# Thought stage of a four-layer model: wide products in four 32-column groups, gates placed between the steps, mix summed in PSUM

## The diff under test

The hidden product is turned round: the 8 rows (padded to 32 columns) are stationary and 256 weight columns move, and four such products, one for each quarter of the hidden width, write to four groups of 32 PSUM partitions. The gelu then works on 128 x 256. Two transposes and a copy turn it, the second product runs as eight products in the same four groups, a copy brings the four partial sums to SBUF, and a product with a 0/1 matrix `select` adds them. Only two of the eight gate products remain ahead of the chain; the other six stand between the products of the first three steps, with their sigmoids and the making of z in the same order on ScalarE. The 8-row normalisation has two fused operations in place of three. In the mix, z is added on TensorE by a product with the identity into the PSUM bank that takes the turned message, and statistics and normalisation read the bank. Two small inputs are loaded more.

```diff
@@ -2254,7 +2254,9 @@
-def thought_stage(core, w_in, gate_w_in, rows_in, columns_in, wide_rows_in, steps=4, hidden=1024, eps=1e-6):
+def thought_stage(core, w_in, gate_w_in, rows_in, columns_in, wide_rows_in, hidden_bias_in, select_in, steps=4, hidden=1024, eps=1e-6):
...
@@ -2262,21 +2264,26 @@
-    HB = hidden // P
+    HB, GROUP = hidden // P, 32
+    GROUPS = P // GROUP
+    PER = hidden // GROUPS
+    assert PER == C
...
-        columns = st.sb("columns", [P, HB + 2 * KT])
+        columns = st.sb("columns", [P, 2 * KT])
+        hidden_bias, select = st.sb("hidden_bias", [P, PER]), st.sb("select", [P, B])
...
-        current_t, act_in, acted = st.sb("current_t", [P, KT, B]), st.sb("act_in", [P, HB, B]), st.sb("acted", [P, HB, B])
+        current_t, act_in, acted = st.sb("current_t", [P, KT, GROUP]), st.sb("act_in", [P, PER]), st.sb("acted", [P, PER])
+        acted_t, parts = st.sb("acted_t", [P, PER]), st.sb("parts", [P, C])
...
-        ROUNDS = 3 + steps
-        t_bank, wide_bank, row_bank = bank[4], bank[5], bank[6]
+        up_done, turned, turned_ready = st.sem("up_done"), st.sem("turned"), st.sem("turned_ready")
+        parts_done, parts_ready, blank_ready = st.sem("parts_done"), st.sem("parts_ready"), st.sem("blank_ready")
+        LOADS = 16 * 6
+        t_bank, wide_bank, row_bank, turned_bank, sum_bank = bank[4], bank[5], bank[6], bank[7], bank[3]
...
-            (t[:], source, loaded) for t, source in ((rows, rows_in), (columns, columns_in), (w, w_in), (wide_rows, wide_rows_in))])
+            (t[:], source, loaded) for t, source in ((rows, rows_in), (columns, columns_in), (w, w_in), (hidden_bias, hidden_bias_in),
+                                                          (select, select_in), (wide_rows, wide_rows_in))])
...
@@ -2337,25 +2347,22 @@
             def _(pe):
                 pe.wait_ge(gate_low, 1)
 
-                def gates(i):
-                    for par in range(2):
-                        b = 2 * i + par
-                        need(pe, gate_ready, b - 1)
-                        for c in range(KT):
-                            n = 0
-                            for kt in range(KT):
-                                for a, m in ((0, 0), (0, 1), (1, 0)):
-                                    z = (core.norm_t_high, core.norm_t_low)[m]
-                                    ins = nc.tensor.matmul(bank[par][:, c * S:(c + 1) * S], gate_w[a][:, kt, c * P:(c + 1) * P],
-                                                           z[:, kt, bass.ds(b * S, S)], start=(n == 0), stop=(n == 5))
-                                    n += 1
-                        ins.then_inc(gate_done, 1)
+                def gates(b):
+                    need(pe, gate_ready, b - 1)
+                    for c in range(KT):
+                        n = 0
+                        for kt in range(KT):
+                            for a, m in ((0, 0), (0, 1), (1, 0)):
+                                z = (core.norm_t_high, core.norm_t_low)[m]
+                                ins = nc.tensor.matmul(bank[b % 2][:, c * S:(c + 1) * S], gate_w[a][:, kt, c * P:(c + 1) * P],
+                                                       z[:, kt, b * S:(b + 1) * S], start=(n == 0), stop=(n == 5))
+                                n += 1
+                    ins.then_inc(gate_done, 1)
 
                 gates(0)
-                with pe.Fori(1, PAIRS) as i:
-                    gates(i)
-                pe.wait_ge(loaded, 64)
+                gates(1)
+                pe.wait_ge(loaded, LOADS)
+                pe.wait_ge(blank_ready, 1)
...
@@ -2365,68 +2372,92 @@
                     ins.then_inc(current_t_done, 1)
-                def by_rows(at, operands, count):
-                    for kt in range(count):
-                        ins = nc.tensor.matmul(row_bank[0:B, 0:C], operands[:, kt, :], w[:, at + kt * C:at + (kt + 1) * C],
-                                               start=(kt == 0), stop=(kt == count - 1))
-                    ins.then_inc(product_done, 1)
-                def by_columns(at, width):
-                    for c in range(width // P):
+                def up():
+                    for kt in range(KT):
+                        for g in range(GROUPS):
+                            at = D1 + kt * hidden + g * PER
+                            ins = nc.tensor.matmul(wide_bank[g * GROUP:(g + 1) * GROUP, 0:PER], current_t[:, kt, :], w[:, at:at + PER],
+                                                   start=(kt == 0), stop=(kt == KT - 1))
+                    ins.then_inc(up_done, 1)
+                def down(n):
+                    pe.wait_ge(acted_ready, n + 1)
+                    for j in range(PER // P):
+                        ins = nc.tensor.transpose(turned_bank[:, j * P:(j + 1) * P], acted[:, j * P:(j + 1) * P], core.ident[:])
+                    ins.then_inc(turned, 1)
+                    pe.wait_ge(turned_ready, n + 1)
+                    for j in range(PER // P):
+                        for g in range(GROUPS):
+                            at = D2 + (g * (PER // P) + j) * C
+                            ins = nc.tensor.matmul(row_bank[g * GROUP:(g + 1) * GROUP, 0:C], acted_t[:, j * P + g * GROUP:j * P + (g + 1) * GROUP],
+                                                   w[:, at:at + C], start=(j == 0), stop=(j == PER // P - 1))
+                    ins.then_inc(parts_done, 1)
+                    pe.wait_ge(parts_ready, n + 1)
+                    nc.tensor.matmul(sum_bank[0:B, 0:C], select[:], parts[:], start=True, stop=True).then_inc(product_done, 1)
+                transpose_current(0)
+                for kt in range(KT):
+                    ins = nc.tensor.matmul(sum_bank[0:B, 0:C], current_t[:, kt, 0:B], w[:, AGG + kt * C:AGG + (kt + 1) * C],
+                                           start=(kt == 0), stop=(kt == KT - 1))
+                ins.then_inc(product_done, 1)
+                for n in range(steps):
+                    if 2 * n + 2 < B:
+                        gates(2 * n + 2)
+                    transpose_current(1 + n)
+                    up()
+                    if 2 * n + 3 < B:
+                        gates(2 * n + 3)
+                    down(n)
+                transpose_current(1 + steps)
+                for c in range(KT):
+                    for kt in range(KT):
+                        at = BC + kt * C + c * P
+                        ins = nc.tensor.matmul(wide_bank[:, c * B:(c + 1) * B], w[:, at:at + P], current_t[:, kt, 0:B],
+                                               start=(kt == 0), stop=(kt == KT - 1))
+                ins.then_inc(product_done, 1)
+                pe.wait_ge(z_ready, B)
+                for b in range(B):
+                    pe.wait_ge(sent_ready, b + 1)
+                    need(pe, z_normed, b - AHEAD + 1)
+                    for t in range(QT):
+                        nc.tensor.matmul(bank[b % AHEAD][:, t * C:(t + 1) * C], core.ident[:], z[:, b * QT + t, :], start=True, stop=False)
                         for kt in range(KT):
-                            ins = nc.tensor.matmul(wide_bank[:, c * B:(c + 1) * B],
-                                                   w[:, at + kt * width + c * P:at + kt * width + (c + 1) * P],
-                                                   current_t[:, kt, :], start=(kt == 0), stop=(kt == KT - 1))
-                    ins.then_inc(product_done, 1)
-                transpose_current(0)
-                by_rows(AGG, current_t, KT)
-                for n in range(steps):
-                    transpose_current(1 + n)
-                    by_columns(D1, hidden)
-                    pe.wait_ge(acted_ready, n + 1)
-                    by_rows(D2, acted, HB)
-                transpose_current(1 + steps)
-                by_columns(BC, C)
-                def back(i):
-                    for par in range(AHEAD):
-                        b = AHEAD * i + par
-                        pe.wait_ge(sent_ready, b + 1)
-                        need(pe, mixed_ready, b - AHEAD + 1)
-                        for t in range(QT):
-                            for kt in range(KT):
-                                ins = nc.tensor.transpose(bank[par][:, t * C + kt * P:t * C + (kt + 1) * P],
-                                                          sent[par][:, kt, t * P:(t + 1) * P], core.ident[:])
-                        ins.then_inc(sent_t_done, 1)
-                back(0)
-                with pe.Fori(1, B // AHEAD) as i:
-                    back(i)
+                            ins = nc.tensor.matmul(bank[b % AHEAD][:, t * C + kt * P:t * C + (kt + 1) * P],
+                                                   sent[b % AHEAD][:, kt, t * P:(t + 1) * P], core.ident[:], start=False, stop=(kt == KT - 1))
+                    ins.then_inc(sent_t_done, 1)
...
-                act.wait_ge(loaded, 64)
-                with act.Fori(0, PAIRS) as i:
-                    for par in range(2):
```

(81 more changed lines are left out.)

## What the kernel has to compute

```python
x_norm = layer_norm(x, in_gamma, in_beta)            # x: (8, 256, 256)
thought = x_norm[:, -1, :] @ agg_w + agg_b           # (8, 256)
for _ in range(4):
    t = layer_norm(thought, pn_gamma, pn_beta)
    t = gelu(t @ d1_w + d1_b)                        # (8, 1024)
    thought = thought + (t @ d2_w + d2_b)
broadcast = (thought @ bc_w + bc_b)[:, None, :]
gate = sigmoid(x @ gate_w + gate_b)                  # (8, 256, 256)
out = layer_norm(x + gate * broadcast, out_gamma, out_beta)
```

## Where the time went without the edit

| stretch | what runs | length | TensorE | VectorE | ScalarE | GpSimd | clock |
|---|---|---|---|---|---|---|---|
| 915.0 to 935.0 | normalise, transpose, loads | 20.0 | 10.96 | 14.08 | 10.10 | 4.94 | 0.59 |
| 935.0 to 953.5 | gate products | 18.5 | 14.94 | 3.57 | 11.05 | 1.62 | 0.82 |
| 953.5 to 976.0 | chain, step 1 | 22.5 | 14.37 | 5.66 | 10.47 | 1.42 | 0.77 |
| 976.0 to 995.0 | chain | 19.0 | 14.62 | 2.94 | 0.26 | 0.71 | 0.68 |
| 995.0 to 1014.0 | chain | 19.0 | 8.62 | 8.84 | 0.26 | 8.43 | 0.59 |
| 1014.0 to 1032.9 | chain, step 4 | 18.9 | 13.79 | 4.60 | 0.26 | 2.04 | 0.56 |
| 1032.9 to 1061.6 | mix and last normalisation | 28.7 | 9.20 | 23.86 | 15.12 | 12.41 | 0.52 |

### Its profile

How to read it: one execution, slowest core, us unless ns; L and a number is a source line. 1 busy time by engine, 2 the same in 40 slices (tenths; PEclk the granted TensorE clock), 3 DMA queues, 4 the chain that set the end, 5 groups by cost and what they waited for, 6 DMA issues and landing times. The chain is left out here.

```text
span 3168.4 us, 64476 instructions
## 1 busy us (share of the span) xinstructions
PE 2632.2 (83%) x19745; PEld 2203.5 (70%) x19747; DVE 1942.5 (61%) x5977; ACT 1541.9 (49%) x4638; POOL 911.2 (29%) x804
## 2 busy tenths in 40 slices
PE   6985984899976599999948499999999985279996
PEld 5652553666654499999926499999999982147774
DVE  5666324788762788788833477777777773025554
ACT  5874222999961555555543344454445442013332
POOL 2111784111101322222244301001011014716664
PEclk9996755999986699999979699999999997589998
DMA  6002555800010101011034333332333226436666
GB/s 185 2 34 108 87 93 159 299 2 2 2 42 1 66 34 51 29 57 35 21 117 137 124 102 105 97 102 87 100 105 97 86 69 274 150 108 122 122 120 152
DMA packets 191475, 291.76 MB, mean 92 GB/s; under 512 B 30304, under 2 KB 158488, under 8 KB 188416
## 3 DMA queue, kind: packets, MB, share of 16 engines
q1 hardware_dynamic: 152256, 226.07, 22.3%
q0 software_dynamic: 38976, 62.68, 10.1%
HBM read 110.55 MB, written 94.22 MB: 65 GB/s over the span
## 5 line engine op out<-in xcount | busy, mean ns | idle before, releaser
L609 PE MATMUL bank<-norm_t_high,w 128*128 128x256 f32 (+1 forms) x2176 | 445.8, 287 | 8.4 <-DVE w L791 8.4
L757 ACT ACTIVATE probs<-bank,neg_max 128x256 f32<-128x256 f32 (+1 forms) x512 | 224.5, 443 | 397.7 <-DVE inv L866 389.3
L609 PEld LDWEIGHTS bank<-norm_t_high,w 128*128 128x128 f32 x2176 | 362.5, 193 | 9.0 <-issue 9.0
L1175 ACT ACTIVATE probs<-neg_scores,bound 128x256 f32<-128x256 f32 (+1 forms) x768 | 366.9, 486 | 2.8 <-DVE bound L1246 2.2
L609 PE MATMUL bank<-norm_t_low,w 128*128 128x256 f32 (+1 forms) x1088 | 309.5, 284 | 0.0
L1246 DVE CUSTOM_DVE_ANT_0 neg_scores<-bank,table 128x256 f32<-128x256 f32 (+1 forms) x768 | 261.7, 397 | 60.4 <-PE bank L1087 60.4
L895 POOL TENSOR_TENSOR summed<-turned 128x512 f32<-128x512 f32 x64 | 82.6, 1290 | 711.1 <-DVE turned L817 711.1
L2248 POOL DMA_INDIRECT sums<-shared,norm_t x127 | 198.0, 1559 | 181.0 <-ACT shared L2059 86.6
L667 PE MATMUL bank<-k,q 128*128 128x256 f32 (+1 forms) x1536 | 244.3, 295 | 0.0
L872 DVE SCALAR_TENSOR_TENSOR x_sb<-bank,inv,x_sb 128x256 f32 (+1 forms) x512 | 224.3, 480 | 23.8 <-DVE inv L866 13.2
L609 PE MATMUL bank<-w,out_t 128*128 128x256 f32 x1536 | 226.8, 283 | 10.8 <-DVE out_t L858 10.7
(11 more groups left out here) (395 smaller groups left out, 6006.6 us busy)
## 6 DMA issues: line engine op xcount, KB each, us to landing
z<-norm_t_high SPq DMA_DIRECT2D x96, 256.0 KB, 2.5
z<-norm_t_low SPq DMA_DIRECT2D x96, 256.0 KB, 2.5
rows<-blank SPq DMA_DIRECT2D x1, 21336.0 KB, 65.1
norm_t<-rows SPq DMA_DIRECT2D x127, 168.0 KB
q_turned<-halves SPq DMA_DIRECT2D x256, 64.0 KB
k_turned<-halves SPq DMA_DIRECT2D x256, 64.0 KB
staged<-in_attention SPq DMA_DIRECT2D x12, 1280.0 KB, 6.4
weights<-in_experts SPq DMA_DIRECT2D x1, 13376.0 KB
```

Source lines behind the costliest of these rows:

```text
L609: ins = nc.tensor.matmul(out, stationary(a), moving(c), start=(kt == 0 and m == 0), stop=(kt == n - 1 and m == 2))
L757: ins = nc.scalar.activation(probs[j % 2][:, t, 0:width], s_bank[j % 2][:, score_columns(causal, t)], ACT.Exp, bias=neg_max[j % 2][:, t:t ...
L1175: ins = nc.scalar.activation(probs[q % 2][g][:, t, 0:width], neg_scores[g][:, t, 0:width], ACT.Exp, bias=bound[q % 2][:, g, t:t + 1], scal ...
```

## Measured

New time over old: 0.9829, so faster.

The changed kernel takes 3116.78 us (median of 8 runs, 3111.29 to 3123.17) against 3169.78 us before (8 runs, 3168.44 to 3176.19): ratio 0.9829, 95% interval 0.9818 to 0.9841, so 53 us or 1.7% faster. The time forecast was 3141.5 us with a range of 3131 to 3153. The way was right, the gain nearly twice as large as forecast. The profiled execution took 3115.15 us, with a span of 3113.4 us and a mean granted clock of 0.900 (0.896 before).

A forecast was written before the change was run, and what follows sets the result against it. The prediction took the thought stage as serial, so that all that shortens its chain shortens the kernel. Start 11, steps 25, copy -6 and mix -2 sum to 28 us gained: 3141.5 us, range 3131 to 3153.

The forecast's parts named there:

- The chain's start: Thought stage: with two gate products ahead, the first transpose starts near 941.6, not 952.98; gain about 11 us.
- Groups run side by side: Steps' two products: the four groups overlap, so each product takes 2.1 us at 1.2 GHz, 4.2 for both.
- The price of a step at the low clock: Last step of the chain, without a gate product: 11.7 us at 1.2 GHz.
- The clock in the steps: Chain's steps: products priced at 1.2 GHz; about 13.3 us for three steps, 51.6 in all against 77, gain about 25.
- gate products' surplus of 1.5 us: First three steps: a gate product behind the hidden product shows 1.5 us more than the gelu it covers.
- GpSimd's additions: Fourth step: additions now start behind the last gelu and should hold up VectorE's copy of the last thought; loss about 6 us.
- The mix: Mix: VectorE saves 5.4 us, TensorE's work per batch grows from 1.1 to about 3.4 at low clock; loss about 2.
- The way in which I had the kernel slower: Steps: groups do not overlap, each product takes 6.8 us, eight add 38, giving 3179 us; chance of slower 0.03.

## Review

### Why the gain was nearly twice the forecast

**The main cause.** The two wide products of each step, run in four groups of 32 columns side by side, are the larger part of the gain. With these products put back to their serial form and all else as changed, the four steps took 66.30 us together in place of 37.69, and the kernel 3144.21 us in place of 3116.78. Part of these 28.6 us is the clock: the serial form stood at a granted clock of 0.70 in its first three steps, the grouped form at 1.00. With the groups kept and all gate products ahead of the chain, where the clock was low, the steps took 43.44 us, so 5.75 of the gain need both the groups and the gate products between them. The other shares of the stage's 50.3 us, from the traces before and after: 12.0 at the start, 9.9 of them since the chain no longer waits for six of the eight gate products; and 9.4 in the fourth step, where GpSimd's additions no longer hold VectorE. Together with 28.6 for the groups that is 50.0. What is left over, the fused normalisation, the work added to the steps and the mix, nets to 0.3.

**The chain's start: right in size, in part for another reason.** I read that the first transpose waited for gate products whose results it does not need, and expected 11 us. From the same point of the stage the first thought now comes after 6.93 us, before after 18.92, 12.0 less. With all eight gate products put ahead again it came after 16.83, so the order of the products is worth 9.9 of the 12.0. The other 2.1 came with the rest of the edit, which also writes the eight products out in place of a loop; no run separates it.

**Groups run side by side: right.** Sixteen instructions of 256 moving columns took 6.13 us in a row before the change; grouped they take 1.94 at the low clock and 1.07 at the full one, as I had read from the grouped products of layer 1's attention (1.07). The Trainium skill, TensorE: Matmul & The Clock Gate, in "Part 3: Packing small matmuls — row/col tiling", states that small products in different column groups run at the same time and gives 2.38 times for three of them; the trace agrees, with 6.13 / 1.94 = 3.2 times for four. That is a lower bound, for I had read the 6.13 as being all at the low clock, and the granted clock was 0.58 over it. The price of a step at the low clock was nearly right too: 11.7 us forecast for a step without gate products (the terms as I listed them add up to 11.45), 11.04 measured.

**The clock in the steps: the step that failed.** I took 1.2 GHz for the whole chain and thus 13.3 us for each of the first three steps, gate products' surplus of 1.5 us included. They took 8.88 to 8.89 us at a granted clock of 1.00. This term missed by 13 us, the last step's by 0.7. I had taken the low clock over from the chain before the change, where it sank to 0.56, without asking what the gate products would do to it in their new places. Two runs show it. With all gate products ahead of the chain and the groups kept, the granted clock was 0.68 in the first step and 0.50 in the others, and these took 11.0 us each. With two gate products computed again for nobody in the fourth step, the clock stayed at 1.00 and that step fell from 11.04 to 8.89 us. So of the 4.4 us by which each of the three steps was overpriced about 2.2 are the clock, net of the gate products' own time, about 1.6 the surplus that I had added for these, and 0.7 the price of a step at the low clock. The surplus was nearly absent, since at the full clock the gelu nearly covers a gate product. TensorE's transposes begin 0.44 us behind the gelu's end in the first step (945.02 to 945.46) and 0.05 behind it in the fourth, which has no gate product, so 0.4 us shows and not 1.5.

**GpSimd's additions: half right.** I said that they would leave the fourth step, and that of the 9.4 us gained about 6 would be lost again, since they would hold VectorE's copy of the last thought. They run beside that copy (974.72 to 984.58), but it took 0.71 us in place of 0.28. From last thought to message it takes 3.77 us in place of 2.43, a loss of 1.34 where 6 were forecast, and only 0.43 of it is the copy. Most of the rest is the clock, a term that I had not named: VectorE waits 1.97 us for the message's product at a clock of 0.50 and 1.15 before the change, when it was 0.95; with the fourth step filled with gate products it stood at 1.00 and the wait was 1.15 again. That the later start is what saves the 9.4 us was shown by making all of z in the first three steps, so that the additions could start earlier: they then met the second fused operation of the fourth step's 8-row normalisation and held it for 9.93 us, and the step took 20.48. The Trainium skill, SBUF — State Buffer, in "SBUF: two separate sides", states that a VectorE operation with two SBUF inputs and a GpSimd operation that reads SBUF, or a VectorE operation in a two-port mode and any of GpSimd's, lock each other out for a whole instruction. The trace agrees in that the fused operation, with two SBUF inputs, is held. It differs in the length, and the measurement decides: one addition takes 1.23 us (9.86 / 8), and the fused operation was held through all eight while the copy got in after 0.43.

**The mix: mis-sized.** I forecast a loss of 2 us, since TensorE takes on more at a low clock than VectorE is rid of. In the changed kernel it was a gain of 0.3: 28.37 us from the message to the next stage before, 28.09 after; the four other kernels with this mix took 26.68 to 27.51 for the same stretch. The mechanism is seen: the first batches run at the low clock, with 1.06 us for a tile's identity product in place of 0.60, and VectorE waits 7.4 us for them, where before it waited 2.2 for its first addition. The clock then rises, as I had said it would (0.81 on the mean of this stretch, 0.52 before), and later batches take 2.33 us in place of 3.05.

**The sum.** The forecast's terms add up to a gain of 28.4 us (11 at the start, 77.0 less 51.6 in the steps, a loss of 6 at the copy and of 2 in the mix). The stage gained 21.9 us more: 13.9 in the steps, 4.7 between last thought and message, 2.3 in the mix and 1.0 at the start. Together that is the stage's 50.3; the other 2.7 of the whole kernel's gain of 53 us lie outside the stage and stay open. The range was too narrow because it held the clock fixed in the steps: that term's 13 us by themselves lead out of it. The way in which I had the kernel slower, groups that do not overlap, did not occur.

What stays open: why the copy slipped between GpSimd's additions and the two other operations did not. In both long holds VectorE's operation came 0.13 us behind the first addition, in the short one some 3 us behind it. In three other kernels of the study the same copy came 2.0 to 4.5 us behind and took 0.59 to 0.72. A run that separates the moment from the kind of operation was not tried.

### What to carry to other kernels

When a chain of short dependent steps leaves TensorE idle, try independent products in the gaps: here gate products in the gaps showed about 0.4 us a step, took 9.9 us off the start and, with the grouped products, kept the full clock, with which a step took 8.9 us in place of 11.0. Before pricing a product by its rows in the old profile, ask at which granted clock these stood and whether the change alters what the engine does in the gaps. Products of few rows are worth turning so that the rows are stationary and split over four column groups: here that was 28.6 us of four steps. A long run of GpSimd operations belongs where VectorE does not meet it on the chain. And a stage's parts move by 1 us or more from one execution to the next with the same code, so compare part by part before a small gain is put down to an edit.

### What the runs showed of the hardware that I had not expected

A TensorE that was busy without a break did not keep the full clock. With the serial products, the granted clock fell from 1.00 to 0.50 inside a product of 128 x 128 stationary weights and 8 moving columns, in a stretch in which the engine was busy for 1.42 of 1.50 us, and stayed at 0.50 in the next, with 1.50 of 1.50. In the changed kernel, whose products move 256 columns, it stayed at 1.00 with 6.47 to 6.51 us busy of 8.90, behind gaps of the same length.

Added work can shorten a kernel's critical stage: 24 unused matmul instructions took the fourth step from 11.04 to 8.89 us and the way from last thought to message from 3.77 to 2.83, since the granted clock was 1.00 in both. In the pause behind the message it fell to 0.50 all the same, and the first batches of the mix ran at that.

GpSimd's additions held one VectorE operation on 8 x 256 values through eight instructions in a row, 9.80 us before the change and 9.93 when all of z was made in the first three steps, while a copy of the same size beside them took 0.71 us. What makes the difference is open.
